# A 16-image convolution, expert and window network: the tail after the last image reordered over four engines

### What is the reference?

```python
x = x + _L0_conv_ref(_ln_c(x), L0_conv_w)              # 3x3 depthwise, signs of the taps
t = _to_tokens(x)
t = t + _L0_ffn_ref(_ln_t(t), ...)                     # 4 experts, top 2, gelu
x = _from_tokens(t, x)
x = x + _L1_conv_ref(_ln_c(x))                         # window ratio num / denum
t = _to_tokens(x)
t = t + _L1_ffn_ref(_ln_t(t), W1, b1, W2, b2)          # two binary layers

def _quantize_activations_groupwise(x):
    n = x.shape[0]
    gs = n // NUM_GROUPS
    xq = jnp.zeros_like(x)
    for g in range(NUM_GROUPS):
        ag = x[g * gs:(g + 1) * gs]
        gamma = jnp.max(jnp.abs(ag))
        xq = xq.at[g * gs:(g + 1) * gs].set(jnp.clip(ag * QB / (gamma + EPS), -QB + EPS, QB - EPS))
    return xq
def _bitlinear(x, W, b):
    y = jnp.einsum('btc,oc->bto', x, Wb) + b           # Wb: signs by group
    return _quantize_activations_groupwise(y)
h = _bitlinear(x, W1, b1)
h = jax.nn.gelu(h, approximate=False)
out = _bitlinear(h, W2, b2)
```

### What was edited?

In the tail, the low halves of `u2` (`low`), which the six `binary_hidden` need, are made by VectorE inside step 15, right after the maximum of y1's second chunk, and the clip of `hq` leaves the step: the last gelu of `hq` moves behind the last chunk, each third of `hq` is clipped by itself in the tail, and TensorE takes them through `last_out`, after the six `binary_hidden`. The spread of y1's maxima (`spread_maxima(0, ...)`) moves ahead of the window sums, and the spread for group 3's outputs ahead of y2 of image 12. Norm 3 of image 15 is applied by ScalarE (scale and shift, tile by tile) in place of two VectorE operations over the whole image. The three output clips of group 3 move from VectorE to GpSimd. In every step the output clip of VectorE comes before the maxima of y1's second and third chunk instead of after them.

```diff
@@ -332,6 +332,7 @@
         gscale_steps = [sem(f"gscale{i}_steps") for i in range(2)]
         last_out_done = sem("last_out_done")
         last_gelu = sem("last_gelu")
+        last_clipped = sem("last_clipped")
         last_h2 = sem("last_h2")
         h2_gelu = sem("h2_gelu")
         h2_ready = sem("h2_ready")
@@ -548,23 +549,13 @@
                                   fw2s[:, c, :], start=(c == 0), stop=(c == HCH - 1))
                 last.then_inc(y2p_ready, 1)
 
-            def out_tiles(src, h, first, end, dst):
-
-                for o in range(first, end):
-                    t = HALF[h][0] + o
-                    for c in range(HCH):
-                        last = mm(dst[0:TP, o * CH:(o + 1) * CH], src[:, c, t * TP:(t + 1) * TP],
-                                  fw2s[:, c, :], start=(c == 0), stop=(c == HCH - 1))
-                if HALF[h][0] + end == HALF[h][1]:
-                    last.then_inc(y2p_ready, 1)
-
-            def last_out(i):
+            def last_out(src, banks, base):
 
                 for c in range(HCH):
-                    pe.wait_ge(last_h2, HCH * i + c + 1)
+                    pe.wait_ge(last_h2, base + c + 1)
                     for h in range(2):
                         for o, t in enumerate(range(*HALF[h])):
-                            last = mm(last_banks[i][h][0:TP, o * CH:(o + 1) * CH], y1[i][:, c, t * TP:(t + 1) * TP],
+                            last = mm(banks[h][0:TP, o * CH:(o + 1) * CH], src[:, c, t * TP:(t + 1) * TP],
                                       fw2s[:, c, :], start=(c == 0 and o == 0), stop=(c == HCH - 1), skip_group_check=True)
                         if c == HCH - 1:
                             last.then_inc(y2p_ready, 1)
@@ -774,14 +765,13 @@
                 if doing_c and doing_m:
                     pe.wait_ge(y1_copied, 2 * HCH * d + 4)
                     binary_hidden(2, 1, aux[2])
-                chunks(22, 23)
                 if is_last(n, steady):
                     pe.wait_ge(ln_done[4], 2 * b + 2)
                     pe.wait_ge(x3_steps, X3_DONE * b + X3_NUM)
                     to_channels(u2, 0, aux[1], u2T_ready)
                     pe.wait_ge(gelu_done, n * CHUNKS + CHUNKS - 2)
                     to_channels(u2, 1, hp[0], u2T_ready)
-                chunks(23, 24)
+                chunks(22, 24)
                 if doing_a and not doing_m:
                     pe.wait_ge(w1h_set, 1)
                     pe.wait_ge(w1l_set, 1)
@@ -796,43 +786,39 @@
 
                 b, d, f = IMAGES - 1, LAST - 1, LAST - GROUP - 1
                 copied = 2 * HCH * d
-                pe.wait_ge(h2_ready, f + 1)
-                pe.wait_ge(part_ready, SEGS * IMAGES - 1)
-                out_tiles(hq, 0, 0, 1, yp[0])
                 pe.wait_ge(y1_copied, copied)
                 pe.wait_ge(u2l_ready, 2 * d + 2)
                 for c, h, bank in last_hidden:
                     binary_hidden(c, h, bank)
-                out_tiles(hq, 0, 1, 4, yp[0])
                 pe.wait_ge(part_ready, SEGS * IMAGES)
-                out_tiles(hq, 1, 0, 3, yp[1])
+                last_out(hq, yp, 0)
+                spread_maxima(0, 128, GROUPS, aux[0][:, 384:512])
                 pe.wait_ge(ln_done[3], b + 1)
                 pe.wait_ge(y1_copied, copied + 3)
                 window_rows(xn3, 0, aux[2], box, boxs_ready)
                 window_rows(xn3, 1, hp[1], box, boxs_ready)
-                spread_maxima(0, 128, GROUPS, aux[0][:, 384:512])
                 pe.wait_ge(sq_ready, b + 1)
                 pe.wait_ge(y1_copied, copied + 2 * HCH)
                 window_rows(sq3, 0, aux[1], boxn, boxq_ready)
                 window_rows(sq3, 1, hp[2], boxn, boxq_ready)
                 pe.wait_ge(s2_ready, 2 * b + 2)
-                last_out(0)
                 pe.wait_ge(gall_ready[0], GROUPS)
                 spread_maxima(1, TP, GROUPS - 1, aux[0][0:TP, 384:384 + TP])
+                last_out(y1[0], last_banks[0], HCH)
                 pe.wait_ge(s2_ready, 2 * b + 1)
                 pe.wait_ge(qs_ready, 2 * b + 1)
                 window_channels(qs, 0, 1, den_ready)
                 pe.wait_ge(qs_ready, 2 * b + 2)
                 window_channels(qs, 1, 2, den_ready)
                 pe.wait_ge(y2_ready, 2 * f + 1)
-                last_out(1)
+                last_out(y1[1], last_banks[1], 2 * HCH)
                 pe.wait_ge(den_copied, 2 * b + 1)
                 window_channels(s2, 0, 1, num_ready)
                 pe.wait_ge(den_copied, 2 * b + 2)
                 window_channels(s2, 1, 2, num_ready)
                 pe.wait_ge(gall_ready[1], GROUPS - 1)
                 pe.wait_ge(y2_ready, 2 * (f + 1) + 1)
-                last_out(2)
+                last_out(y1[2], last_banks[2], 3 * HCH)
                 spread_maxima(1, TP, GROUPS, aux[0][0:TP, 384:384 + TP])
 
             pe.wait_ge(warm_set, 1)
@@ -913,8 +899,7 @@
                     if c == 0:
                         act.wait_ge(y2p_ready, 2 * (n - 2 - GROUP) + 2)
                     piece = nc.scalar.activation(hq[:, c, :], y1[sb_][:, c, :], ACT.Gelu, scale=gscale[0][:, 0:1])
-                    if c == HCH - 1:
-                        piece.then_inc(h2_gelu, 1)
+                    piece.then_inc(last_gelu, 1)
 
                 def y2_scale(group, i):
 
@@ -1029,8 +1014,6 @@
                 chunks(20, 21)
                 if doing_c and doing_m:
                     y1_copy(2, 0, 0)
-                if is_last(n, steady):
-                    next_h2(2)
                 chunks(21, 22)
                 if doing_a:
                     act.wait_ge(gate_steps, GATE_DONE * a + GATE_X)
@@ -1052,6 +1035,8 @@
                     high(u2h, 0, aux[1], u2T_ready, b, u2h_ready)
                     high(u2h, 1, hp[0], u2T_ready, b, u2h_ready)
                 chunks(23, 24)
+                if is_last(n, steady):
+                    next_h2(2)
 
             def tail():
 
@@ -1065,9 +1050,15 @@
                 def y2_scale(i):
                     nc.scalar.mul(y2[i][:, :, :], y2[i][:, :, :], gscale[1][0:TP, 0:1]).then_inc(y2_scaled, 1)
 
+                act.wait_ge(last_gelu, HCH)
                 for q, (c, h, bank) in enumerate(last_hidden):
                     act.wait_ge(y1p_ready, 2 * HCH * d + q + 1)
                     nc.scalar.copy(y1[d % GROUP][:, c, hcols(h)], bank[:, 0:hwidth(h)]).then_inc(y1_copied, 1)
+                act.wait_ge(rstd_ready[3], b + 2)
+                for t in range(TILES):
+                    last = nc.scalar.activation(xn3[:, t, :], tok[b % GROUP][:, t, :], ACT.Identity,
+                                                bias=shift[3][:, t:t + 1], scale=rstd[3][:, t:t + 1])
+                last.then_inc(ln_done[3], 1)
                 act.wait_ge(ln_done[3], b + 1)
                 nc.scalar.activation(sq3[:, :, :], xn3[:, :, :], ACT.Square).then_inc(sq_ready, 1)
                 for h, bank in enumerate((aux[2], hp[1])):
@@ -1100,7 +1091,7 @@
         @block.vector
         def _(dve):
             v = nc.vector
-            def ln_stats(k, src, img, on_act=True):
+            def ln_stats(k, src, img, on_act=None):
 
                 c = Count(dve, ln[k], img * LN_VAR)
                 for t in range(TILES):
@@ -1112,7 +1103,7 @@
                 c.done(v.scalar_tensor_tensor(m2[k][:, :], st[k][:, :, 2], CH * LN_EPS[k], st[k][:, :, 5], ALU.add, ALU.add))
                 c.wait()
 
-                once = on_act and k in LN_ACT
+                once = k in LN_ACT if on_act is None else on_act
                 if once:
                     v.tensor_scalar(nmean[k][:, :], msum[k][:, :], -0.5, None, ALU.mult)
                 c.done(v.scalar_tensor_tensor(d2[k][:, :], mdif[k][:, :], 0.25 if once else 1.0, mdif[k][:, :],
@@ -1407,16 +1398,21 @@
                     gate(a, sa)
                 if doing_m:
                     add_expert(n, j, 6)
+                    for group, i in out_images(n, j, g, steady):
+                        if i < GROUP - 1:
+                            out_shared(group, i)
                 if doing_c:
                     y1_max(1)
+                    if is_last(n, steady):
+                        low(u2l, u2h, 0, aux[1], u2h_ready, b, u2l_ready)
+                        low(u2l, u2h, 1, hp[0], u2h_ready, b, u2l_ready)
                     y1_max(2)
                     if has_maxima(n, j, steady):
                         y1_group_max(HCH * d + HCH, GROUP * HCH)
                 if doing_m:
                     for group, i in out_images(n, j, g, steady):
-                        out_shared(group, i)
-                if is_last(n, steady):
-                    clip_h2(n - 1 - GROUP, hq)
+                        if i == GROUP - 1:
+                            out_shared(group, i)
 
             def tail():
 
@@ -1432,30 +1428,25 @@
 
                 def last_clips(i):
                     for c in range(HCH):
-                        dve.wait_ge(last_gelu, HCH * i + c + 1)
```

(47 more changed lines are left out.)

### What did one profiled run look like?

The page is one execution under the profiler, slowest core; times in us unless marked ns, Lnnn a source line. Parts: engine busy times, 40 slices in busy tenths (PEclk is TensorE's granted clock), DMA queues, the critical chain, the costliest instruction groups (busy, mean ns, idle before and its releaser), DMA issues.

```text
span 806.0 us, 17726 instructions
## 1 busy us (share of the span) xinstructions
PE 775.2 (96%) x6421; PEld 737.9 (92%) x6421; DVE 672.8 (83%) x1755; ACT 544.9 (68%) x1425; POOL 168.7 (21%) x136
## 2 busy tenths in 40 slices
PE   9899999999999999999999999999999999999792
PEld 4699989999999999999999999989999999999782
DVE  6677888888889888888988889888888989873877
ACT  4457576767769495776949678585866849576560
POOL 4201131312131211312123131211312131120212
PEclk9799999999999999999999999999999999999996
DMA  6000000000000000000000010000000000000004
GB/s 148 1 1 2 1 16 2 16 1 17 1 17 2 16 2 1 16 2 16 16 17 16 2 31 2 17 18 13 21 2 22 11 17 17 2 16 2 16 2 105
DMA packets 29427, 12.88 MB, mean 16 GB/s; under 512 B 28726, under 2 KB 29209, under 8 KB 29338
## 3 DMA queue, kind: packets, MB, share of 16 engines
q1 hardware_dynamic: 29338, 11.71, 6.2%
HBM read 6.89 MB, written 4.82 MB: 15 GB/s over the span
## 4 chain that ended last, share of the span: by engine, by line
PE 82%; DVE 9%; ACT 5%; issue 2%; POOL 1%; DMA 0%; ACTq 0%; DVEq 0%; POOLq 0%
PE yp L595 27%; PE hp L509 9%; PE hp L510 7%; PE hp L511 7%; PE aux L547 5%; PE aux L516 5%; PE aux L522 5%; PE aux L500 3%; PE yp L590 2%; PE aux L541 2%; PE aux L542 2%; ACT xn L928 1%; PE aux L763 1%; PE aux L762 1%; PE aux L528 1%
## 5 line engine op out<-in xcount | busy, mean ns | idle before, releaser
L595 PE MATMUL yp<-w2s,h 128*112 128x96 f32 x2688 | 322.9, 260 | 0.0
L858 ACT ACTIVATE h<-hp 128x448 f32<-128x448 f32 (+1 forms) x384 | 193.7, 505 | 186.6 <-PE hp L511 185.9
L595 PEld LDWEIGHTS yp<-w2s,h 128*112 128x112 f32 x2688 | 308.0, 178 | 3.5
L1537 POOL TENSOR_TENSOR ln_rstd<-ln_var,minus_half 112x7 f32<-112x7 f32 x63 | 111.6, 1771 | 420.1 <-DVE ln_var L1121 420.1
L509 PE MATMUL hp<-uh,w1h 97*128 97x448 f32 (+1 forms) x384 | 164.2, 427 | 0.0
L510 PE MATMUL hp<-ul,w1h 97*128 97x448 f32 (+1 forms) x384 | 131.8, 343 | 0.0
L511 PE MATMUL hp<-uh,w1l 97*128 97x448 f32 (+1 forms) x384 | 131.4, 342 | 0.0
L1146 DVE SCALAR_TENSOR_TENSOR conv<-xpad,taps,conv 96x784 f32<-96x784 f32 x124 | 127.6, 1029 | 3.3
L869 ACT ACTIVATE part<-yp,gates 112x96 f32<-112x96 f32 x448 | 117.5, 352 | 0.0
L1225 DVE TENSOR_TENSOR tok<-tok,part 112x384 f32<-112x384 f32 (+1 forms) x128 | 70.3, 549 | 48.1 <-ACT part L869 45.3
L511 PEld LDWEIGHTS hp<-uh,w1l 97*128 97x128 f32 x384 | 72.7, 189 | 3.3
(11 more groups left out here) (187 smaller groups left out, 1212.7 us busy)
## 6 DMA issues: line engine op xcount, KB each, us to landing
tok<-in_x_dram SPq DMA_DIRECT2D x16, 294.0 KB, 3.1
out_dram<-y SPq DMA_DIRECT2D x12, 294.0 KB, 2.9
out_dram<-u SPq DMA_DIRECT2D x2, 294.0 KB, 3.3
w_raw<-in_L_ffn_w_dram SPq DMA_DIRECT2D x1, 576.0 KB
w2s<-in_L_ffn_w_dram SPq DMA_DIRECT2D x1, 576.0 KB, 6.7
kst<-in_const_dram SPq DMA_DIRECT2D x1, 531.0 KB, 4.3
out_dram<-x SPq DMA_DIRECT2D x1, 294.0 KB, 2.9
out_dram<-xn SPq DMA_DIRECT2D x1, 294.0 KB, 3.0
```

Source lines behind the costliest of these rows:

```text
L595: last = mm(yp[seg % 2][0:TP, i * CH:(i + 1) * CH], hbuf[k % 4][:, i * TP:(i + 1) * TP], w2s[:, e, c, :], start=False, stop=(c == HCH - 1) ...
L858: nc.scalar.activation(hbuf[k % 4][:, 0:wd], hp[k % 3][:, 0:wd], ACT.Gelu).then_inc(gelu_done, 1)
L1537: gp.tensor_tensor(rstd[k][:, :], var[k][:, :], minus_half[:, :], ALU.pow).then_inc(rstd_ready[k], 1)
```

### How long did it take before?

| what | us |
|---|---|
| median of 3 runs | 809.22 (808.01 to 810.61) |
| profiled execution: its own time | 807.89 |
| its span in the profile | 806.0 |
| TensorE busy | 775.2 (96% of the span) |
| VectorE busy | 672.8 (83%) |
| ScalarE busy | 544.9 (68%) |
| GpSimd busy | 168.7 (21%) |
| window 735 to 758 us: TensorE / VectorE / ScalarE busy | 22.37 / 15.17 / 13.61 of 23 |
| window 758 to 762 us | 0.78 / 3.96 / 0.97 of 4 |
| window 762 to 806 us (the tail) | 26.94 / 32.96 / 16.09 of 44 |

### Did it help?

Run time went down by 0.64%.

The kernel after the change takes 803.0 us (median of 9 runs, 801.76 to 806.07) where the kernel before takes 809.11 us (9 runs). The ratio is 0.9936, with a 95% interval of 0.9922 to 0.9950: about 5.2 us, 0.6%, faster. The profile of before comes from an execution of 807.89 us, with a span of 806.0 us.

The account below looks back on a forecast made before the run. TensorE was taken to bound the loop, a chain of waits between engines the tail; 1.8 us at the gelus and 3.2 us behind them sum to 5.0 us, giving 804.3 us, between 802.2 and 806.9 us.

Parts of the forecast that it names:

- 1.8 us up to the last gelus: Tail, before the last gelus: earlier low halves and spread let them start near 770.5 instead of 772.27 us, 1.8 us won.
- 3.2 us between them and the last maximum: Tail behind the gelus: earlier group 3 scale and clips on GpSimd start reciprocals at about 781.7 us; 3.2 us won.
- the two output clips as 2.35 us of clips and their waits: Tail, ahead of the reciprocals: two clips, 2.35 us with their waits, leave VectorE, which began the reciprocals at 786.92 us.
- The products of TensorE near 788 us: End of the tail: with the reciprocals earlier, TensorE's last products, about 788 us, were claimed to be near the path.
- 3 us forecast: Join of step 15 and tail: the low halves, at 761.11 us before, were to come about 3 us earlier.
- Norm 3 by ScalarE: Norm 3 in the tail: about even, since ScalarE's activations replace two VectorE operations.
- The rival: Tail and loop: GpSimd's clips and sums delay VectorE, the early clip delays each step's norm; about 812 us, slower chance 0.03.
- The loop: Loop steps: the early output clip moves GpSimd's sum and may shorten an add, but TensorE does not wait there; counted nothing.

### Why was the prediction right in its sum, and where a step of it was off?

**The outcome.** The forecast was 804.3 us, 5 us less, all of it in the tail: 1.8 us up to the last gelus and 3.2 us between them and the last maximum. The change gave 5.2 us (803.0 us; ratio 0.9936, 0.9922 to 0.9950). In two profiles of the changed kernel the tail, from a common mark in step 15 (the y1 product that waits for VectorE's `y`), is 47.32 and 48.37 us, against 52.90 us before.

**The main cause.** The change removed waits between the first of the last gelus and image 15's reciprocals: this stretch took 14.65 us before and 10.81 us after, and it is the part that repeats (14.64 and 14.65 us in two more profiles of the old tail, 10.86 us in the second profile of the changed kernel). Two parts of the change make it up. With the two spreads of maxima put back alone it is 12.99 us, 2.18 us longer: the spread of group 3 (images 9 to 11) then stands behind the 42 matmuls of y2 of image 12 in TensorE's list, and ScalarE waits 2.08 us for the scale, which holds back its last gelus. With the three output clips put back on VectorE alone it is 12.37 us, 1.56 us longer: VectorE has to wait for ScalarE's last output scales and clip before it may begin the reciprocals. Together that is 3.74 us of the 3.84 us that this stretch lost; each part was taken away from the changed kernel by itself, so that the two add up is not shown. By whole executions both matter too: the ratio to the kernel before is 0.9985 with the spreads put back and 0.9961 with the clips put back, against 0.9936. With TensorE at full clock in both orders (idle-time matmuls put into the idle stretch of each) the tails are 51.26 and 47.32 us: 3.94 us for the order as a whole, and 1.64 us, the rest of 5.58 us, for the clock that the kernel before lost.

**The forecast for this stretch** (3.2 us up to the last maximum) named the same causes and was low by 0.6 us: the last maximum came 3.8 us closer to the gelus. Its reading of the two output clips as 2.35 us of clips and their waits was off: one clip had taken 1.93 us instead of 0.50 us beside GpSimd's sum, about 1 us of which held up the reciprocals (an estimate from the ends of ScalarE's scales, 785.32 us, and the start of the reciprocals, 786.92 us). The products of TensorE near 788 us that it took to be near the path were not: TensorE then waited 3.20 us for VectorE's last maximum.

**The step that failed** is the 1.8 us up to the gelus, put down to the low halves made earlier and the spread moved ahead. A profile pair shows 1.53 us there (from the mark to the first of the last gelus 19.17 and 17.64 us), so the size looks right, but the reason is another. The low halves did come 3.8 us earlier from the mark (3 us forecast), and the scale was ready before the gelu. With the kernel before's order untouched and only three idle-time matmuls in its 3.2 us idle stretch, the same distance is 17.62 us. At full clock the two orders are level up to the gelus, in one profile of each. Parts of the new order do give something there (with the two spreads put back the distance is 0.54 us longer, both at the slow clock; with norm 3 on VectorE 0.52 us longer, both at full clock), so the rest of it must take about as much back. The runs don't show which part does; a candidate is GpSimd's inverse root, which takes longer in the new order (below). What the kernel before lost there was TensorE's clock: idle from 758.0 to 761.25 us, it ran y1 at 1.2 GHz, and a product of 448 columns took 0.57 instead of 0.37 us. That the forecast's 1.8 us nearly matched, and the sum with it, is therefore luck in this part. By moving the low halves ahead the change puts y1 directly behind the step's last products, at 2.4 GHz. The idle stretch lies behind them now, and is 2.8 us instead of 3.2. The Trainium skill, TensorE: Matmul & The Clock Gate, section "HAM oscillation — how this bites in real kernels", states that waits between bursts of matmuls can bring the clock back to its lower level, so that the next burst starts slow. The trace agrees that the clock falls behind such a wait, but in the kernel before the first products behind it still ran at or near full clock (six of y2 in 0.83 us, 448 columns of y1 in 0.44 and 0.37 us), and the slow ones followed 2 us after the wait had ended. At unequal clocks the comparison would have credited the order with all of it.

**The clock is also one reason why executions differ.** In the first profile of the changed kernel it stayed at 2.4 GHz and 42 matmuls of y2 took 4.34 us; in the second, with the same idle stretch of 2.8 us, it was at 0.52 of full speed from 764 to 766 us, they took 5.96 us, and the tail was 1.05 us longer. So the profile with the shortest span, 799.6 us, shows more of a gain (6.4 us) than the 5.2 us from the ratio of the medians. It is not the only reason: with the stretch filled, four executions still lay between 801.21 and 803.92 us.

**Norm 3 by ScalarE** was taken as about even. In the profiles it is worth a little: with VectorE applying it and the clock held up by idle-time matmuls, the tail is 48.08 us, 0.76 us longer. The times of whole executions don't show this (802.31 us, against 802.8 us with ScalarE and the stretch filled). Without these matmuls it was 49.95 us, since the clip of `hq` came later, TensorE was idle for 3.50 us, and 42 matmuls took 7.06 us. The norm's own path is longer with ScalarE, whose seven activations take 2.61 us: the normed image is ready 15.6 us from the mark, against 14.3 us. In exchange VectorE ends its maxima sooner, and their spread came at 14.72 us from the mark instead of 15.95 us.

**The rival** was that GpSimd's clips and sums would hold VectorE up, and make the kernel slower. The outcome refutes it, but the contention is there. GpSimd's three clips took 0.75 us each, and VectorE's first reciprocal beside one of them 2.55 us, as before. A clip of VectorE beside GpSimd's sum took 1.14 us instead of 0.57 us in the changed kernel; it cost nothing, because the last clip waited for ScalarE's gelu anyway. The other way round it stands on the path: GpSimd's inverse root for norm 3 took 2.69 us in the changed kernel, where the three clips of `hq` run beside it on VectorE, and 1.48 us with the low halves and these clips at their old places, where VectorE's maxima run beside it. In the changed kernel the norm's scale and shift on ScalarE, the window sums and the gelus wait for this root, so up to 1.2 us (2.69 less 1.48, an estimate) may be lost there; no run moved these clips alone, and what they cost is not shown. The Trainium skill, SBUF — State Buffer, section "Who interferes with whom", states that a VectorE operation which needs the port pair shared with GpSimd (a `tensor_scalar` in a two-port mode, or two inputs in SBUF) and a GpSimd one block each other whole, the second one waiting. The second output clip of group 3 in the kernel before agrees: it began at 784.65 us, within GpSimd's sum (783.48 to 786.21 us), and ended at 786.58 us. So does the expert sum of the loop: 1.63 us beside GpSimd's sum, 0.46 us once the output clip had moved that sum forward.

**The loop** was counted as nothing. With the new order of the loop alone the ratio is 0.9987 (0.9978 to 0.9996), so up to 1.8 us may come from there, and the one profile of that kernel doesn't show where. In the profile pair the mark in step 15 came 0.8 us earlier after the change, but among profiled kernels with the same new loop it came anywhere between 752.02 and 754.38 us. That share, and how much the earlier join alone would give at full clock, stay open.

### What carries over to other kernels?

When a scale or a maximum is wanted by several engines, put the small matmul that spreads it ahead of the long product in TensorE's list, and keep an engine's last heavy chain (here the reciprocals) free of work that waits for another engine. Before crediting a shorter tail to its new order, compare the granted clock and the length of identical matmuls in both profiles, and fill the idle stretch with idle-time matmuls in both kernels: that separates order from clock, and was itself worth 0.24% in the kernel before. When a small operation of GpSimd is on the path, look at what VectorE does beside it.

### What did the runs show of the hardware?

An idle stretch of TensorE of 2.8 us was followed by a fall to 1.2 GHz in two of four profiles with one and the same order up to there (4.34, 4.34, 5.96 and 5.96 us for the same 42 matmuls), and in the one profile with 3.5 us by a longer slow time (7.06 us). Behind 3.2 us the clock fell in both profiles, and behind 4.4 us in the one there is (448 columns in 0.71 and 0.57 us). The fall can come after work has begun again: behind the idle stretch of 3.2 us, in the kernel before, the first four products of y1 took what they take at full clock or little more (0.44, 0.37, 0.40 and 0.48 us), and then those of 448 columns 0.57 us. In the other profile with this stretch the first six matmuls behind it were already slow, 1.44 instead of 0.83 us. In the one profile with two idle-time matmuls, 1.67 us in all, in this stretch, and in each of the two with three (2.42 us), in the stretches of 3.5 and 3.2 us, the clock stayed at 2.4 GHz.

Operations of GpSimd and VectorE lengthened each other: a GpSimd inverse root of 112x7 took 1.48 us beside VectorE's maxima, 2.69 us beside three VectorE clips and 3.46 us beside a VectorE centre operation and the same clips; a VectorE clip of 112x672 took 0.50 us by itself and 1.93 us beside a GpSimd sum, which itself took 2.73 instead of 1.6 us.
